# A modulated linear followed by a GRU: the work ahead of step 0 in another order

### Which function is being tuned?

```python
# x: (8, 256, 256) batch, time, channel; y: the condition (8, 256)
ys = y / sqrt(256)
d = rsqrt(einsum('bi,io->bo', ys * ys, weight * weight) + 1e-8)
x = x + einsum('bsi,io->bso', x * ys[:, None, :], weight) * d[:, None, :]
Xz, Xr, Xh = x @ Wxz.T + bxz, x @ Wxr.T + bxr, x @ Wxh.T + bxh   # all steps
H = y
for t in range(256):
    Z = sigmoid(Xz[t] + H @ Whz.T + bhz)
    R = sigmoid(Xr[t] + H @ Whr.T + bhr)
    H_tilda = tanh(Xh[t] + (R * H) @ Whh.T + bhh)
    H = Z * H + (1 - Z) * H_tilda
    Y[t] = H @ Whq.T + bhq
out = x + Y
```

### Which lines change?

x comes in five pieces (block 0, the rest of the first quarter, and the three other quarters) instead of four equal ones. The linear of the first two pieces stands ahead of the norm. The two biases of a gate come to the partitions by four loads of single words and are added on VectorE, where a load of two rows and eight small products on TensorE had summed them. ScalarE modulates pieces 2 and 3, with the batch's d as its scale, in sixteen instructions each; VectorE keeps pieces 0, 1 and 4. The orders on VectorE and ScalarE ahead of step 0 change with it.

```diff
@@ -53,8 +53,8 @@
     BC = BLOCK * B
     SLOTS = 2 * BLOCK
     NB = T // BLOCK
-    GROUPS = 4
-    GC = T * B // GROUPS
+    STEPS = ((0, BLOCK), (BLOCK, T // 4), (T // 4, T // 2), (T // 2, 3 * T // 4), (3 * T // 4, T))
+    PIECES = len(STEPS)
     PARTS = 3
     Z_GROUPS = PARTS + 1
     R, Z, G = 0, 1, 2
@@ -169,9 +169,11 @@
 
             return step_bank(k, t)[:, KC * BC + 2 * B:KC * BC + 2 * B + PART]
 
-        def lin_bank(i, m):
-
-            return (chunk_bank[0], chunk_bank[1], (y_bank, r_bank), chunk_bank[1])[i][m]
+        def lin_bank(i, m, lo, hi):
+
+            bank = (chunk_bank[0], chunk_bank[0], chunk_bank[1], (y_bank, r_bank), chunk_bank[1])[i][m]
+            at = B * (STEPS[i][0] if i == 1 else 0)
+            return bank[:, at + lo * B:at + hi * B]
 
         def pre(parity, gate, m, lo, hi):
 
@@ -234,7 +236,7 @@
 
         def x1_count(n):
 
-            return 1 + KC * max(0, n + 1 - NB // GROUPS)
+            return 1 if n == 0 else 2 + KC * max(0, n + 1 - NB // 4)
 
         LAST = NB - 1
         LAST_COLS = (slice(0, BC // 2), slice(BC // 2, 3 * BC // 4), slice(3 * BC // 4, BC))
@@ -252,15 +254,16 @@
         @block.sync
         def _(sp):
             def load_x(i):
-                at = slice(i * GC, (i + 1) * GC)
+                at = slice(B * STEPS[i][0], B * STEPS[i][1])
                 sp.dma_start(x[:, :, at], x_cm[:, :, at]).then_inc(ld_x[i], 16)
 
             load_x(0)
             load_x(1)
+            load_x(2)
             sp.dma_start(w_rec[:, :, :, :], w_rec_cm).then_inc(ld_wrec, 16)
-            load_x(2)
+            load_x(3)
             sp.dma_start(w_in[:, :, :, :], w_in_cm).then_inc(ld_win, 16)
-            load_x(3)
+            load_x(4)
             sp.dma_start(w_out[:, :, :], w_out_cm).then_inc(ld_wout, 16)
             for q in range(2):
                 sp.sem_inc(stored[q], 16)
@@ -295,7 +298,10 @@
         def _(act):
             act.dma_start(cond[:, :, :], cond_cm).then_inc(ld_cond, 16)
             act.dma_start(w_mod[:, :, :], w_mod_cm).then_inc(ld_wmod, 16)
-            act.dma_start(bias_rows[:, :, :], gate_bias[0:2, :, :]).then_inc(ld_bias, 16)
+            for gate in range(2):
+                for row in range(2):
+                    act.dma_start(gate_bx_bh[:, gate, row, :], gate_bias[row, gate, :].rearrange("(k p) -> p k", p=P),
+                                  allow_slow_non_contiguous=True).then_inc(ld_bias, 16)
             act.dma_start(z_bx_bh[:, :, :], z_bias).then_inc(ld_zbias, 16)
             act.dma_start(bq[:, :], out_bias).then_inc(ld_bq, 16)
 
@@ -304,9 +310,23 @@
             act.wait_ge(ld_wrec, 16)
             for gate in GATE_ORDER:
                 nc.scalar.activation(w_part[0][:, gate, :, :], w_rec[:, gate, :, :], ACT.Copy).then_inc(part_ready, 1)
-            for i, gate in enumerate(GATE_ORDER):
+            def second_part(i):
+
                 act.wait_ge(rest_ready, i + 1)
-                nc.scalar.activation(w_part[1][:, gate, :, :], w_rec_rest[:, gate, :, :], ACT.Copy).then_inc(part_ready, 1)
+                nc.scalar.activation(w_part[1][:, GATE_ORDER[i], :, :], w_rec_rest[:, GATE_ORDER[i], :, :], ACT.Copy
+                                     ).then_inc(part_ready, 1)
+
+            def modulate_by_act(i):
+
+                act.wait_ge(d_ready, 1)
+                act.wait_ge(linp_ready, i + 1)
+                lo, hi = STEPS[i]
+                for k in range(KC):
+                    for b in range(B):
+                        mul = nc.scalar.activation(
+                            lin[:, k, lo:hi, b], lin_bank(i, k, 0, hi - lo).rearrange("p (t b) -> p t b", b=B)[:, :, b],
+                            ACT.Copy, scale=d[:, k, b:b + 1])
+                mul.then_inc(lin_by_act, 1)
 
             def seed_z(parity, j):
 
@@ -326,12 +346,17 @@
                     nc.scalar.activation(scan_add(k, t).rearrange("p (b i) -> p b i", i=3)[:, :, 0::2],
                                          h_scanned(k, (t - 1) % SLOTS).unsqueeze(2).to_broadcast([P, B, 2]), ACT.Copy)
 
+            second_part(0)
+            second_part(1)
+            modulate_by_act(2)
+            second_part(2)
             act.wait_ge(wide_ready, 1)
-            act.wait_ge(lin_ready, 1)
+            act.wait_ge(lin_ready, 2)
             for i in range(2 * KC):
                 seed_gate(0, i // KC, i % KC)
+            modulate_by_act(3)
             act.wait_ge(z_seeded, 1)
-            act.wait_ge(lin_ready, 3)
+            act.wait_ge(lin_by_act, 2)
             feed_scan(0)
 
             for t in range(T):
@@ -392,24 +417,24 @@
             def scale_x(i):
 
                 dve.wait_ge(ld_x[i], 16)
-                steps = slice(i * T // GROUPS, (i + 1) * T // GROUPS)
+                lo, hi = STEPS[i]
                 for k in range(KC):
                     nc.vector.tensor_tensor(
-                        xs[:, k, steps, :], x[:, k, i * GC:(i + 1) * GC].rearrange("p (t b) -> p t b", b=B),
-                        ys[:, k, :].unsqueeze(1).to_broadcast([P, T // GROUPS, B]), ALU.mult).then_inc(xs_ready[k], 1)
+                        xs[:, k, lo:hi, :], x[:, k, B * lo:B * hi].rearrange("p (t b) -> p t b", b=B),
+                        ys[:, k, :].unsqueeze(1).to_broadcast([P, hi - lo, B]), ALU.mult).then_inc(xs_ready[k], 1)
 
             def modulate_steps(i, k, lo, hi):
 
-                at = i * T // GROUPS
+                at = STEPS[i][0]
                 return nc.vector.tensor_tensor(
-                    lin[:, k, at + lo:at + hi, :], lin_bank(i, k)[:, lo * B:hi * B].rearrange("p (t b) -> p t b", b=B),
+                    lin[:, k, at + lo:at + hi, :], lin_bank(i, k, lo, hi).rearrange("p (t b) -> p t b", b=B),
                     d[:, k, :].unsqueeze(1).to_broadcast([P, hi - lo, B]), ALU.mult)
 
             def modulate(i):
 
-                dve.wait_ge(linp_ready, i + 1)
-                for k in range(KC):
-                    mul = modulate_steps(i, k, 0, T // GROUPS)
+                dve.wait_ge(linp_ready, 2)
+                for k in range(KC):
+                    mul = modulate_steps(i, k, 0, STEPS[i][1] - STEPS[i][0])
                 mul.then_inc(lin_ready, 1)
 
             def take_z(parity, m):
@@ -456,30 +481,28 @@
             dve.wait_ge(ld_wmod, 16)
             nc.vector.tensor_tensor(w_mod_sq[:, :, :], w_mod[:, :, :], w_mod[:, :, :], ALU.mult).then_inc(wsq_ready, 1)
             scale_x(1)
-            first_rest(0)
+            scale_x(2)
             dve.wait_ge(dsq_ready, 1)
             nc.vector.tensor_scalar(d_sq[:, :, :], z_rec_bank[:, 0:KC * B].rearrange("p (k b) -> p k b", k=KC),
                                     EPS, None, ALU.add).then_inc(d_sq_ready, 1)
+            first_rest(0)
+            scale_x(3)
             first_rest(1)
-            dve.wait_ge(bias_summed, 1)
-            nc.vector.tensor_copy(gate_bias_cm[:, :, :], z_bank[:, 0:2 * KC]
-                                  .rearrange("p (g k) -> p g k", g=2)).then_inc(bias_ready, 1)
-            dve.wait_ge(ld_zbias, 16)
-            own(nc.vector.tensor_tensor(bias_z[:, :], z_bx_bh[:, 0, :], z_bx_bh[:, 1, :], ALU.add))
-            scale_x(2)
-            first_rest(2)
-            second_rest(0)
             dve.wait_ge(d_ready, 1)
             modulate(0)
             dve.wait_ge(lin_ready, 1)
             for k in range(KC):
-                add = add_x(k, slice(0, GC))
+                add = add_x(k, slice(0, BC))
             add.then_inc(x1_ready, 1)
-            second_rest(1)
+            dve.wait_ge(ld_bias, 64)
+            nc.vector.tensor_tensor(gate_bias_cm[:, :, :], gate_bx_bh[:, :, 0, :], gate_bx_bh[:, :, 1, :], ALU.add
+                                    ).then_inc(bias_ready, 1)
             modulate(1)
-            scale_x(3)
-            second_rest(2)
-            modulate(2)
+            first_rest(2)
+            dve.wait_ge(ld_zbias, 16)
+            own(nc.vector.tensor_tensor(bias_z[:, :], z_bx_bh[:, 0, :], z_bx_bh[:, 1, :], ALU.add))
+            for i in range(3):
+                second_rest(i)
             dve.wait_ge(in0_ready, 1)
             for m in range(KC):
                 at = (m * Z_GROUPS + PARTS) * B
@@ -488,6 +511,11 @@
             seed.then_inc(z_seeded, 1)
             for m in range(KC):
                 take_z(0, m)
+            scale_x(4)
+            dve.wait_ge(lin_ready, 2)
+            for k in range(KC):
+                add = add_x(k, slice(BC, B * STEPS[1][1]))
+            add.then_inc(x1_ready, 1)
             dve.wait_ge(ld_bq, 16)
             dve.wait_ge(scan_set, 1)
 
@@ -694,13 +723,13 @@
 
             def lin_tiles(i):
 
+                lo, hi = STEPS[i]
                 for k in range(KC):
                     pe.wait_ge(xs_ready[k], i + 1)
                     for m in range(KC):
-                        mm = nc.tensor.matmul(lin_bank(i, m)[:, :], w_mod[:, k, m * P:(m + 1) * P],
```

(39 more changed lines are left out.)

### What does the profiler show before the change?

The page is one execution under the profiler, slowest core; times in us unless marked ns, Lnnn a source line. Parts: engine busy times, 40 slices in busy tenths (PEclk is TensorE's granted clock), DMA queues, the critical chain, the costliest instruction groups (busy, mean ns, idle before and its releaser), DMA issues.

```text
span 635.9 us, 40091 instructions
## 1 busy us (share of the span) xinstructions
PE 624.7 (98%) x16890; PEld 566.6 (89%) x16890; DVE 465.4 (73%) x3794; ACT 279.5 (44%) x2119; POOL 4.5 (1%) x11
## 2 busy tenths in 40 slices
PE   8999999999999999999999999999999999999987
PEld 3589999999999999999999999999999999999976
DVE  3888777776777777777777777777677777767776
ACT  2244444444444444444444444444444444444443
POOL 0200000000000000000000000000000000000000
PEclk9955555555555555555555555555555555555555
DMA  7000000000000000000000000000000000000000
GB/s 265 2 4 4 5 12 5 3 13 4 13 4 13 4 5 12 5 12 5 11 6 4 13 4 13 4 5 12 5 12 5 12 5 4 12 4 13 4 12 12
DMA packets 7176, 8.87 MB, mean 14 GB/s; under 512 B 1618, under 2 KB 5458, under 8 KB 6996
## 3 DMA queue, kind: packets, MB, share of 16 engines
q1 hardware_dynamic: 6416, 6.03, 3.0%
q10 hardware_dynamic: 580, 0.28, 0.2%
HBM read 4.21 MB, written 2.10 MB: 10 GB/s over the span
## 4 chain that ended last, share of the span: by engine, by line
PE 93%; DVE 4%; ACT 1%; DMA 1%; issue 1%; DVEq 0%
PE chunk_bank L691 53%; PE z_rec_bank L691 13%; PE chunk_bank L668 12%; PE z_bank L668 6%; PE y_bank L653 6%; PE chunk_bank L700 2%; DMA x<-x_cm 1%; PE chunk_bank L605 1%; DVE lin L404 1%; DVE r_hidden L538 1%; DVE hidden L584 1%; DVE r_hidden L542 0%; DVE r_hidden L546 0%; ACT scan_mul L343 0%; DVE xs L397 0%
## 5 line engine op out<-in xcount | busy, mean ns | idle before, releaser
L691 PE MATMUL chunk_bank<-r_hidden,w_part 128*128 128x8 bf16 x6144 | 206.3, 169 | 0.2
L691 PEld LDWEIGHTS chunk_bank<-r_hidden,w_part 128*128 128x128 bf16 x6144 | 184.7, 105 | 19.5 <-issue 0.6
L343 ACT ACTIVATE scan_mul<-z_pre 128x16 f32<-128x16 f32 x256 | 57.2, 224 | 196.8 <-DVE z_pre L550 196.8
L691 PEld LDWEIGHTS chunk_bank<-hidden,w_part 128*128 128x128 bf16 x3072 | 102.8, 104 | 30.8 <-DVE hidden L584 6.0
L691 PE MATMUL chunk_bank<-hidden,w_part 128*128 128x8 bf16 x3072 | 125.2, 173 | 4.4 <-DVE hidden L584 3.9
L691 PE MATMUL z_rec_bank<-hidden_parts,w_part 128*128 128x24 bf16 x3072 | 121.6, 181 | 0.1
L691 PE MATMUL chunk_bank<-hidden_parts,w_part 128*128 128x8 bf16 x3072 | 117.8, 168 | 0.0
L538 DVE TENSOR_TENSOR r_hidden<-r_bank,hidden 128x8 f32<-128x8 f32 x256 | 42.6, 166 | 97.0 <-ACT r_bank L341 95.3
L691 PEld LDWEIGHTS z_rec_bank<-hidden_parts,w_part 128*128 128x128 bf16 x3072 | 103.3, 104 | 0.2 <-DVE z_rec_bank L486 0.2
L691 PEld LDWEIGHTS chunk_bank<-hidden_parts,w_part 128*128 128x128 bf16 x3072 | 101.5, 104 | 0.0
L584 DVE TENSOR_TENSOR_SCAN hidden<-scan_mul,r_bank 128x24 f32<-128x24 f32 x256 | 52.0, 203 | 58.0 <-ACT r_bank L346 52.2
(11 more groups left out here) (92 smaller groups left out, 801.5 us busy)
## 6 DMA issues: line engine op xcount, KB each, us to landing
x<-x_cm SPq DMA_DIRECT2D x4, 512.0 KB, 8.1
out_cm<-result SPq DMA_DIRECT2D x15, 128.0 KB, 2.2
w_rec<-w_rec_cm SPq DMA_DIRECT2D x1, 768.0 KB, 8.5
w_in<-w_in_cm SPq DMA_DIRECT2D x1, 768.0 KB, 10.2
w_mod<-w_mod_cm ACTq DMA_DIRECT2D x1, 256.0 KB, 5.7
w_out<-w_out_cm SPq DMA_DIRECT2D x1, 256.0 KB, 10.6
out_cm<-result SPq DMA_DIRECT2D x1, 64.0 KB, 2.5
out_cm<-result SPq DMA_DIRECT2D x2, 32.0 KB, 1.9
```

The lines of the kernel that those rows point to most:

```text
L343: nc.scalar.activation(scan_mul[:, :, 2::3], z_pre[:, :, :], ACT.Sigmoid, scale=-1.0)
L691: return nc.tensor.matmul(cols, w_part[wp][:, gate, k, m * P:(m + 1) * P], moving, start=first, stop=True, skip_group_check=True)
```

### What were the times without the change?

| | before |
|---|---|
| time, three runs | 636.91, 635.19, 635.29 us (median 635.29) |
| the profiled execution, time and span | 637.65 us, 635.9 us |
| TensorE busy | 624.7 us (98%) |
| VectorE busy | 465.4 us (73%) |
| ScalarE busy | 279.5 us (44%) |
| GpSimd busy | 4.5 us (1%) |

### What was expected?

It took the head before step 0, with TensorE busy almost throughout, as the bound: 0.98 us of bias products saved, partly eaten by later seeds, starts step 0 some 0.5 us earlier. Forecast 634.5 us, range 632.4 to 635.9.

### Faster or slower?

The kernel needs nearly the same time, 0.27% less.

| | before | after |
|---|---|---|
| median of 20 executions | 636.71 us | 634.71 us |
| lowest and highest | 634.91, 638.85 us | 634.15, 636.52 us |
| the profiled execution, time and span | 637.65, 635.9 us | 634.15, 632.4 us |

The ratio of after to before is 0.9973, 95% interval 0.9965 to 0.9982: about 1.7 us, or 0.27%, faster. The means, 636.40 and 634.79 us, differ by 1.61 us, the medians by 2.00.

A forecast was written before the change was run, and what follows sets the result against it.

The forecast's parts named there:

- This step: Head, first linear: pieces 0 and 1 again take 6.51 us for 512 columns; norm ends near 14.8, d near 18.4 us.
- its worst case: First linear cut in two keeps TensorE's passes slow through piece 2: 2.8 us more, about 637.5 us; slower 0.07.
- the low end of its range: Head: w_mod lands earlier behind a smaller x, fast passes come sooner; up to 3 us gained; range starts at 632.4 us.
- its sum: Head ahead of step 0: bias products' saving, partly eaten by later seeds; step 0 begins some 0.5 us earlier.
- The bias products: TensorE, head: eight small products go, 0.98 us; block 0's input products can begin near 21.7 instead of 22.69 us.
- ScalarE's share: ScalarE, head: sixteen modulates at 0.15 us end near 21, seeds near 23, R and G products near 24.8 us.
- The second sixteen modulates: ScalarE, step 0: they delay its sigmoid, but under the last piece's linear, about 3.5 us inside step 0 as before.
- The four loads of single words: Head: the four small bias loads have until about 19.7 us to land.
- The steps themselves: The 256 steps behind the head keep their products, so whatever the change brings is paid once.

### Why was the prediction right in its time and wrong in its reason?

**The main cause, outright.** Before, part of the executions did the first long linear, 512 columns of x against the modulating weight w_mod, at TensorE's slow passes: its eight passes took 6.51 us in one execution of the unchanged program (637.65 us) and 3.67 us in another (635.30 us), and step 1 started at 31.21 and 28.23 us. By their times, eleven of 20 were of the long kind, in a group of its own from 636.59 us up. The change takes these long executions away (one of 20 is left): the linear of block 0 now starts at 5.03 us, right behind the warming products on zeros, instead of at 7.51 after a pause of 1.9 us. Of the 1.61 us between the means (636.40 and 634.79), 1.12 are the upper group's (636.40 less the 635.28 of the lower nine) and 0.49 are what the change gains over a short execution of before.

**How that was shown.** Filling the pause with six more products on zeros, with all loads and the order of the kernel before, brought all eleven executions to 635.90 us or less, ratio to before 0.9982, with 3.67 us for the eight passes. Taking six warming products away from the changed kernel took its whole gain, ratio 0.9999, and its linear took 2.07 + 4.23 us instead of 1.05 + 2.85. With the first quarter of x again in one load the changed kernel fell back to 0.9990. The load of that quarter in two pieces alone, in the kernel before, landed the weight 1.6 us sooner and gained nothing, 0.9998, since the linear still waited for the whole quarter.

**Where the prediction failed.** It said that the norm would end near 14.8 us again and its result d come near 18.4, because the first two pieces of x have together the 512 columns that took 6.51 us. This step took the passes' speed from one profile as fixed. The norm ended at 10.81 and d came at 14.08 us. The profile of before had the sign in it: eight passes of 512 columns took 6.51 us in one place and 3.70 in another. The prediction used that for its worst case, and named the opposite (an earlier weight and fast passes sooner, up to 3 us) only as the low end of its range. This low end is what happens against a long execution of before: 637.65 to 634.15 us in the two profiles.

That 634.5 us lay close to the measured 634.71 is luck. The prediction took its head from a long execution and its starting time, 635.29 us, from three times of which two were short; over 20 executions the median of before was 636.71. It forecast a gain of 0.8 us, of which its sum gives 0.5 and no term the rest, where the medians show 2.0. The start was 1.4 us too low and the gain 1.2 us too small, and the two misses nearly cancel.

**The bias products.** The eight small products that summed the gates' biases, 0.98 us on TensorE, were the sum's one saving. With them put back the changed kernel took 634.59 us, no more than without (634.71). TensorE waits 1.30 us anyway ahead of the input products of the gates R and G, until ScalarE has put the biases into their banks (the seeds), and 0.67 us with the products in. The term was real on TensorE and, in the changed kernel, not on the path.

**ScalarE's share.** The sixteen modulates ahead of the seeds were put at an estimated 0.15 us each and took 0.21 (3.42 us in all). They also began 1.19 us behind d, at 15.27 us, since the weight part ahead of them on ScalarE waited for VectorE until 14.7. So the seeds end 5.84 us behind d where the sum had 4.6. This is what eats the lead. Against the short execution of before, whose norm ended at 11.82 us, TensorE ends the norm 1.01 us sooner and is rid of the small products; it reaches the input products of block 0 at 17.62 instead of 19.70 us, but the R and G products only at 19.97 instead of 20.59. Of 2.08 us, 0.62 are left behind the seeds; step 1 starts 0.80 us sooner (27.43, 28.23), since in the short execution of before step 0's Z products also waited for VectorE, whose seed for them ended at 23.21 us, just ahead of their start at 23.26.

**What held.** The second sixteen modulates stay under the last piece's linear, 3.7 us inside step 0 as before. The four loads of single words are not waited for: VectorE adds the biases at 15.55 us straight behind its work. The steps themselves take what they took: 604.97 us from step 1 to the end after, 604.69 and 605.17 in the two profiles of before. These small differences were not followed up.

**What stays open.** One execution of each group of the unchanged program was profiled; that all the others divide in the same way is read from their times. The changed kernel's two profiles without a longer pause (with and without the small bias products) show short passes from the end of the warming products on; what its one execution of 636.52 us did is not known. That the longer executions of the changed kernel with the first quarter of x in one load, or with four warming products, are also ones with slow passes was not profiled; both profiles fell on shorter ones. With four warming products even the fastest execution showed slow passes.

### What carries over to other kernels?

When the same instruction takes twice as long in one place as in another, take its price as a state of the engine that the change can move, not as a constant, and look whether the times of the kernel lie in two groups before trusting one profile's head. Warming products are safest when they last until the real products start, although three profiles here had fast passes behind a pause of 1.5 to 1.9 us; six more of them here were worth about two thirds of a rearrangement over several engines. Work taken off a busy engine's queue pays only up to the next wait on that queue, so price the wait (here ScalarE's seeds) before counting the work.

### What did the runs show of the hardware?

TensorE showed two levels here. Products of 512 bf16 columns started every 0.43 us in the warming stretch, which is the 1.2 GHz level (512 / 0.43 = 1.2 columns per ns). With sixteen of them, the last started 0.21 us apart from about 6 us on, which is 2.4 GHz. An fp32 pass of 512 columns took 0.86 us in the first linear of the long execution of before and 0.43 later.

When the passes turned short differed from profile to profile. In the changed kernel and in the short execution of before it was inside the ten warming products, which took 4.00 and 4.33 us instead of 4.45; with sixteen products it was near 6 us. In two profiles (the kernel before with its first load in two, the changed kernel with the first quarter in one load) all ten products were slow, 4.45 us, and the passes behind a pause of 1.5 us were short. In the long execution of before TensorE did 4.45 us of products, stood still for 1.9 us, and the passes got short only near 13 us, after 5.7 us more of work. With four warming products it was near 10.5 us.

The Trainium skill, page "TensorE: Matmul & The Clock Gate", section "Part 1: The HAM clock gate", says that 1.2 GHz is the default, that activity releases 2.4 GHz, and that the moment varies between runs of one kernel. These runs agree, with 6.51 and 3.67 us for the same eight passes of the same program.

The granted clock of the profile does not show this. These are windows of the long execution of before (the window's us, busy us of TensorE, its weight loads, VectorE, ScalarE and GpSimd, then granted clock, DMA share, GB/s):

```profile
5.00:10.00 5.00, 3.12 (x5) 1.17 (x4) 3.19 (x5) 0.00 (x0) 0.00 (x0) 1.00 1.01 341
...
20.00:25.00 5.00, 5.00 (x28) 3.45 (x27) 5.00 (x9) 0.76 (x4) 0.00 (x0) 1.00 0.00 0
...
35.00:40.00 5.00, 4.21 (x137) 3.85 (x135) 4.52 (x36) 2.08 (x16) 0.00 (x0) 0.50 0.02 5
```

The column reads 1.00 at 5 to 10 us, where a pass takes 0.86 us, as at 20 to 25, where it takes 0.43; it falls to 0.50 later, inside the steps. In this head the level has to be read from the length of a pass or of an fp32 weight load (0.34 us against 0.19).

A load on one queue also set when a load on another landed: with 128 KB instead of 512 KB of x issued first on SyncE's queue, w_mod on ScalarE's landed 3.4 instead of 5.7 us after its issue, with the same bytes of x in all. Put back into one load in the changed kernel, 5.7 us returned. How much a split gains is not settled: in the kernel before, with its first load in two, it was 4.1 us. The Trainium skill, page "DMA: Bandwidth & Descriptors", section "Queues, rings and completion order", says that each DMA engine takes turns between the queues, a packet at a time. More and smaller packets of x (6688 on that queue after, 6416 before, for the same 6.03 MB) would fit that, but no run here tells packet size from the order of the loads.
